# First feed-forward tiles prepared inside the attention layers, loads moved, eight staging slots

**Profile.** One profiled execution on the slowest core, in us unless ns is written; L12 is line 12 of the kernel. 1 busy time (PEld: TensorE's weight loads), 2 busy tenths in 40 slices (PEclk: granted clock), 3 DMA queues, 4 the chain that ended last, 5 costly groups with the idle time before them and its releaser, 6 DMA issues.

```text
span 1919.9 us, 31392 instructions; the slowest of 8 cores (1898.2 to 1919.9 us)
## 1 busy us (share of the span) xinstructions
PE 1625.5 (85%) x11044; PEld 933.7 (49%) x11044; DVE 1146.1 (60%) x2119; ACT 1005.9 (52%) x1360; POOL 219.3 (11%) x222
## 2 busy tenths in 40 slices
PE   2498846576389999999997988888978999999998
PEld 1365524344134445444445666665644454444444
DVE  3477556677266676666743554555566766657663
ACT  3487737567155455454545655555535554545543
POOL 1000000000121121111200111111111211112110
PEclk9799968779689999999998998999998999999999
DMA  9988336645771001011013111111220010110100
GB/s 173 263 259 270 116 110 195 186 142 199 178 119 45 35 32 45 23 45 43 25 36 89 35 65 57 67 67 57 97 102 23 23 45 23 45 45 23 45 17 29
DMA packets 59145, 167.53 MB, mean 87 GB/s; under 512 B 5984, under 2 KB 6240, under 8 KB 58992
## 3 DMA queue, kind: packets, MB, share of 16 engines
q1 hardware_dynamic: 50384, 148.22, 23.0%
q0 software_dynamic: 8608, 17.30, 5.7%
HBM read 149.25 MB, written 33.55 MB: 95 GB/s over the span
## 4 chain that ended last, share of the span: by engine, by line
PE 66%; DMA 11%; DVE 10%; issue 6%; ACT 4%; SPq 2%; POOL 1%; DVEq 0%; ACTq 0%; POOLq 0%
PE pb L643 23%; PE pb L630 23%; DMA r_hbm<-xt 3%; PE pb L698 3%; DMA w<-w_t 2%; DMA warena<-wv_t 2%; PE pbf L739 2%; PE pb L619 1%; PE pbf L619 1%; DMA xt<-r_hbm 1%; PE pb L739 1%; PE pbf L757 1%; PE pb L535 1%; PE pb L757 1%; DVE sa L1295 1%
## 5 line engine op out<-in xcount | busy, mean ns | idle before, releaser
L630 PE MATMUL pb<-w,xqT 128*128 128x512 fp8e4 x2048 | 473.1, 383 | 5.2 <-ACT xqT L1021 5.2
L643 PE MATMUL pb<-w,hqT 128*128 128x512 fp8e4 x2048 | 452.0, 379 | 0.0
L643 PEld LDWEIGHTS pb<-w,hqT 128*128 128x128 bf16 x2048 | 199.1, 98 | 234.4
L630 PEld LDWEIGHTS pb<-w,xqT 128*128 128x128 bf16 x2048 | 196.5, 99 | 222.7 <-issue 13.1
L1036 ACT ACTIVATE hbuf<-hbuf 128x1024 f32<-128x1024 f32 x128 | 134.6, 1051 | 121.3 <-DVE hbuf L1443 117.0
L1030 ACT ACTIVATE hqT<-pb,cst 128x1024 bf16<-128x1024 f16 x64 | 71.3, 1113 | 176.2 <-PE pb L619 176.2
L1443 DVE SCALAR_TENSOR_TENSOR hbuf<-pb,fx,b1r 128x512 f32<-128x512 f32 x128 | 94.4, 748 | 79.6 <-PE pb L630 77.1
L1041 ACT ACTIVATE sqjunk<-hbuf 128x1024 bf16<-128x1024 f32 x128 | 135.0, 1054 | 9.3 <-ACT hbuf L1036 0.4
L1443 DVE SCALAR_TENSOR_TENSOR hbuf<-pb,warena 128x512 f32<-128x512 f32 x128 | 94.4, 748 | 73.0 <-PE pb L630 70.7
L698 PE MATMUL pb<-xnT,warena 128*128 128x256 bf16 x1024 | 129.8, 290 | 4.7 <-ACT kT L1094 4.5
L698 PEld LDWEIGHTS pb<-xnT,warena 128*128 128x128 bf16 x1024 | 104.8, 104 | 24.3 <-issue 6.1
(11 more groups left out here) (241 smaller groups left out, 2441.7 us busy)
## 6 DMA issues: line engine op xcount, KB each, us to landing
w<-w_t SPq DMA_DIRECT2D x32, 1024.0 KB, 15.5
xt<-r_hbm SPq DMA_DIRECT2D x57, 512.0 KB, 4.0
w<-w_t SPq DMA_DIRECT2D x42, 512.0 KB, 5.9
r_hbm<-xt SPq DMA_DIRECT2D x37, 512.0 KB, 2.7
y<-xt SPq DMA_DIRECT2D x16, 512.0 KB, 2.9
stage<-w_t SPq DMA_DIRECT2D x14, 512.0 KB, 4.9
xt<-x SPq DMA_DIRECT2D x12, 512.0 KB, 4.9
warena<-w_t SPq DMA_DIRECT2D x8, 512.0 KB, 6.0
```

Of the source, the lines that this page charges most:

```text
L630: m = e.matmul(pb[cb % 4][:], xqT[:, 128 * ic:128 * ic + 128], W8[:, 4096 * cb + 512 * ic:4096 * cb + 512 * ic + 512], start=(ic == 0), st ...
L643: m = e.matmul(pb[4 + oh][:], hqT[:, 128 * hc:128 * hc + 128], W8[:, o:o + 512], start=(hc == 0), stop=(hc == 31))
```

**Old kernel.**

| what | value |
|---|---|
| time, median of 3 runs | 1922.27 us (1920.15 to 1928.9) |
| the profiled execution's own time | 1920.96 us |
| its span on the slowest core | 1919.9 us (all cores 1898.2 to 1919.9) |
| TensorE busy | 1625.5 us, 85% |
| VectorE busy | 1146.1 us, 60% |
| ScalarE busy | 1005.9 us, 52% |
| GpSimd busy | 219.3 us, 11% |
| share of TensorE in the chain that ended last | 66% |

**Task.**

```python
x = x + attn_a(layernorm(x))   # RWKV-like: k, v, r projections of x mixed with its predecessor, wkv scan, Wo
x = x + ffn(layernorm(x))
x = x + attn_b(layernorm(x))   # linear attention with exp features, chunks of 128
x = x + ffn(layernorm(x))      # the same w1, w2 again

def ffn(x, w1, b1, w2, b2):    # w1: 4096x1024, w2: 1024x4096
    h = bitlinear(x, w1, b1)
    h = gelu(h)
    return bitlinear(h, w2, b2)

def bitlinear(x, w, b):
    xn = rmsnorm(x)
    xq = activation_quant(xn)  # row-wise, 127 / max|x|, rounded
    wq = weight_quant(w)       # ternary: clip(round(w / mean|w|), -1, 1) * mean|w|
    return xq @ wq.T + b
```

**Modification.**

- Staging slots: halves 0 to 31 use eight slots (six in `w8`, two in the tile `stage`) where they used six; halves from 32 on keep their slots. `half_step`, which places each load in a group, follows from the slots by the same formula. The tile list of attention A has another order.
- First feed-forward layer, tile 0: its reload from DRAM, statistics, centring and scale are placed in group 7 of attention A, and its scaling to integers, transposes and evacuation at the end of attention A, ahead of the last two output blocks on TensorE.
- Tile 1 of both feed-forward layers: statistics, centring and scale stand ahead of the evacuations of tile 0 (they stood after the fourth); ScalarE scales it at its start, TensorE transposes it after the fourth hidden block of tile 0.
- The bias b1 of the first feed-forward layer is loaded in pieces during the last groups of attention A, as is b2.
- The four weight loads of attention B (GpSimd's queue) go out at tile 2 of the first feed-forward layer; they went out ahead of it.

```diff
--- before.py
+++ after.py
@@ -86,7 +86,8 @@
          ("sb", [16, 257], F32), ("den", [16, 256], F32), ("rcd", [16, 256], F32), ("rhi", [16, 256], BF16),
          ("rlo", [16, 256], BF16), ("headsum", [128, 128], BF16), ("headsel", [16, 1024], BF16),
          ("mixc", [128, 24], F32), ("dec", [128, 24], F32), ("decr", [16, 4], F32), ("ax", [128, 40], F32),
-         ("wacc", [128, 32], F32), ("onesw", [128, 128], F32), ("low", [128, 1024], FP8), ("stage", [128, 2048], F32)]
+         ("wacc", [128, 32], F32), ("stage", [128, 2048], F32), ("low", [128, 1024], FP8),
+         ("onesw", [128, 128], F32)]
 
 
 
@@ -198,8 +199,8 @@
 
     def half_slot(i):
         if i < 32:
-            return "d_st%d" % (i % 6), 8 + i % 6
-        if i < 52:
+            k = (8, 9, 10, 11, 12, 13, -1, -2)[i % 8]
+        elif i < 52:
             k = (-1, -2, 10, 11, 12, 13, -1, -2, 12, 13, -1, -2, 12, 13, -1, -2, 14, 15, -1, -2)[i - 32]
         else:
             k = (16, 17, 18, 19, -1, -2)[(i - 52) % 6]
@@ -287,6 +288,14 @@
                 load_whole(e, i)
             for i in halves[0:8]:
                 load_half(e, i)
+            if gg == 7:
+                e.dma_start(out=ident16[:], in_=dr["c_ident16"]).then_inc(S["d_fc"], 16)
+                e.wait_ge(S["v_mr"], 8)
+                e.dma_start(out=b2r[:], in_=dr["b2_rep"]).then_inc(S["d_fc"], 16)
+            if gg == 8:
+                e.wait_ge(S["v_g"], 32)
+                for j in range(3):
+                    load_bias(e, 0, j)
             if gg:
                 for t in (2 * gg - 2, 2 * gg - 1):
                     k = t % 6
@@ -295,6 +304,11 @@
                     if t + 6 < NCH:
                         e.wait_ge(S["d_r%d" % k], 16 * (t // 6 + 1))
                         e.dma_start(out=xa(t), in_=xv_[:, t + 6, :]).then_inc(S["d_x%d" % k], 16)
+                    if gg == 7:
+                        e.wait_ge(S["d_r%d" % k], 48)
+                        e.dma_start(out=xs(k), in_=r1v[:, k, :]).then_inc(S["d_xl%d" % k], 16)
+                    if t == 14:
+                        load_bias(e, 0, 3)
             for i in range(8 * gg + 11, min(8 * gg + 15, 32)):
                 load_whole(e, i)
             for i in halves[8:]:
@@ -307,10 +321,10 @@
                 e.wait_ge(S["v_m2"], k - 3)
                 e.dma_start(out=dst[:, n - 4, :], in_=xs(n)).then_inc(S["d_xs%d" % (n % 4)], 16)
                 e.wait_ge(S["d_xs%d" % (n % 4)], 16 * (k // 4 - f))
-            if n >= 4 or f == 0:
+            if n in (2, 3) and f == 0:
+                e.wait_ge(S["d_r%d" % n], 48)
+            if n >= 4 or n >= 2 and f == 0:
                 e.dma_start(out=xs(n), in_=src[:, n, :]).then_inc(S["d_xl%d" % (n % 4)], 16)
-            if n == 1 and f == 0:
-                ffn_bias(e, 0)
         for n in range(12, 16):
             e.wait_ge(S["v_m2"], 16 * f + n + 1)
             e.dma_start(out=dst[:, n, :], in_=xs(n)).then_inc(S["d_xs%d" % (n % 4)], 16)
@@ -323,16 +337,11 @@
                              (projf[0:64, :], "proj_t"), (projf[64:128, :], "proj_t")):
                     e.dma_start(out=o, in_=dr[i]).then_inc(S["d_bc"], 16)
 
-    def ffn_bias(e, f):
-        for j in range(4):
-            e.dma_start(out=b1s[f][:, 1024 * j:1024 * j + 1024],
-                        in_=dr["b1_rep"][:, 1024 * j:1024 * j + 1024]).then_inc(S["d_fb%d" % j], 16)
-        if f:
-            e.wait_ge(S["p_uf"], 120)
-        e.dma_start(out=b2r[:], in_=dr["b2_rep"]).then_inc(S["d_fc"], 16)
-        if f:
-            e.wait_ge(S["d_bs0"], 112)
-        e.dma_start(out=ident16[:], in_=dr["c_ident16"]).then_inc(S["d_fc"], 16)
+    def load_bias(e, f, j):
+        if f == 0 and j == 3:
+            e.wait_ge(S["p_wo"], 32)
+        e.dma_start(out=b1s[f][:, 1024 * j:1024 * j + 1024],
+                    in_=dr["b1_rep"][:, 1024 * j:1024 * j + 1024]).then_inc(S["d_fb%d" % j], 16)
 
     def attn_b_dma(e):
         def load_norm(t):
@@ -369,7 +378,12 @@
                 load_resid(2 * gg + 2)
             if gg == 6:
                 e.wait_ge(S["p_qk"], 64)
-                ffn_bias(e, 1)
+                for j in range(4):
+                    load_bias(e, 1, j)
+                e.wait_ge(S["p_uf"], 120)
+                e.dma_start(out=b2r[:], in_=dr["b2_rep"]).then_inc(S["d_fc"], 16)
+                e.wait_ge(S["d_bs0"], 112)
+                e.dma_start(out=ident16[:], in_=dr["c_ident16"]).then_inc(S["d_fc"], 16)
         e.dma_start(out=xs(1), in_=r3v[:, 1, :]).then_inc(S["d_xl1"], 16)
         store(15)
         for n in (2, 3):
@@ -377,9 +391,6 @@
 
     def sync_program(e):
         attn_a_dma(e)
-        e.wait_ge(S["v_ready"], 1)
-        for k in range(4):
-            e.wait_ge(S["d_r%d" % k], 48)
         ffn_stream(e, 0, r1v, r2v)
         attn_b_dma(e)
         ffn_stream(e, 1, r3v, yv)
@@ -392,11 +403,6 @@
             e.dma_start(out=W[:, 8192 * wi:8192 * wi + 8192].rearrange("p (a o) -> p a o", o=C),
                         in_=dr[nm].rearrange("(a p) o -> p a o", p=128)).then_inc(S[sem], 16)
         attn_a_gpsimd(e)
-        for j in range(4):
-            e.wait_ge(S["d_fb%d" % j], 16)
-        for wi, nm in enumerate(BW):
-            e.dma_start(out=W[:, 8192 * wi:8192 * wi + 8192].rearrange("p (a o) -> p a o", o=C),
-                        in_=dr[nm].rearrange("(a p) o -> p a o", p=128)).then_inc(S["d_bw"], 16)
         x_roots(e, 0, 0)
         ffn_gpsimd(e, 0)
         attn_b_gpsimd(e)
@@ -455,11 +461,14 @@
 
         fx = fxs[f]
         e.wait_ge(S["d_fc"], 32 * f + 32)
-        add_bias(16 * f)
         for n in range(16 * f, 16 * f + 16):
             if n % 16 < 15:
                 x_roots(e, f, n + 1)
-                add_bias(n + 1)
+            add_bias(n)
+            if n == 2:
+                for wi, nm in enumerate(BW):
+                    e.dma_start(out=W[:, 8192 * wi:8192 * wi + 8192].rearrange("p (a o) -> p a o", o=C),
+                                in_=dr[nm].rearrange("(a p) o -> p a o", p=128)).then_inc(S["d_bw"], 16)
             o = 32 * (n % 2)
             e.wait_ge(S["v_ms"], n + 1)
             e.tensor_tensor(out=fx[:, o + 24:o + 25], in0=fx[:, o + 23:o + 24], in1=cst[:, 2:3], op=Alu.pow)
@@ -527,7 +536,9 @@
             if i == 0:
                 e.wait_ge(S["v_g"], 4 * gg + 4)
             for half in range(2):
-                if i == 0:
+                if t == 14 and half == 0:
+                    e.wait_ge(S["a_xt"], 1)
+                elif i == 0:
                     e.wait_ge(S["v_res"] if gg else S["a_axt"], 4 * gg - 1 + half if gg else 3 + half)
                 else:
                     e.wait_ge(S["a_axt"] if gg < 6 else S["v_res"], 2 * gg + 5 + half if gg < 6 else 2 * t - 1 + half)
@@ -589,6 +600,9 @@
             e.wait_ge(S["v_p"], 4 * gg + 3)
             proj(2, g["xr"], 3, pb[2], "p_r")
             inverse_rows(gg, 3)
+        e.wait_ge(S["d_fc"], 32)
+        e.wait_ge(S["v_res"], 27)
+        q_transposes(e, 0)
         output(14)
         output(15)
 
@@ -645,9 +659,6 @@
             if k == 3:
                 m.then_inc(S["p_m2"], 1)
 
-        if f == 0:
-            e.wait_ge(S["d_fc"], 32)
-            q_transposes(e, 0)
         for n in range(16 * f, 16 * f + 17):
             first, last = n % 16 == 0 and n < 16 * f + 16, n == 16 * f + 16
             if not last:
@@ -657,12 +668,14 @@
                     h_transposes(n - 1, (1, 2, 4, 5).index(cb))
                 if not last:
                     hidden_block(n, cb)
+                if first and cb == 3:
+                    q_transposes(e, n + 1)
             if not first:
                 if (n - 1) % 16 > 0:
                     e.wait_ge(S["v_m2"], n - 1)
                 for k in range(3):
                     output_block(n - 1, k)
-            if n < 16 * f + 15:
+            if not first and n < 16 * f + 15:
                 q_transposes(e, n + 1)
             if last and f == 0:
                 e.wait_ge(S["a_ht"], 64)
@@ -1005,6 +1018,8 @@
             tanh_r(gg, 3)
             quant(gg, 7)
         quant(8, 0)
+        x_quant(e, 0)
+        xq_evac(e, 0)
 
     def x_quant(e, n):
         fx, o = fxs[n // 16], 32 * (n % 2)
@@ -1041,12 +1056,11 @@
             e.activation(g["sqjunk"][:], hb[:, 1024 * j:1024 * j + 1024], Act.Square,
                          accum_out=fx[:, o:o + 1]).then_inc(S["a_hs"], 1)
 
-        if f == 0:
-            x_quant(e, 0)
-            xq_evac(e, 0)
         for n in range(16 * f, 16 * f + 17):
             first, last = n % 16 == 0 and n < 16 * f + 16, n == 16 * f + 16
-            if not first:
+            if first:
+                x_quant(e, n + 1)
+            else:
                 h_evac(n - 1, 0)
                 h_evac(n - 1, 1)
             if not last:
@@ -1060,10 +1074,13 @@
                 h_evac(n - 1, 3)
             if not last:
                 square(n, 1)
-                for j in (2, 3):
-                    gelu(n, j)
-                    square(n, j)
```

(26 more changed lines are left out.)

**Forecast.** The prediction took TensorE to bound the feed-forward layers, with the change acting where it stands still. Gains of 17 (start), 12 (tile 1) and 10 us (weight preparation) summed to 39 us, 1922 to 1883 us, range 1866 to 1903.

**Outcome.** Change in run time: -1.1%.

With the change the kernel takes 1904.1 us, before it 1922.3 us (medians of 3 runs each), 18.2 us less; the ratio is 0.9893, 95% interval 0.9874 to 0.9912. It is 1.1% faster, about half of the 39 us forecast. The profiled execution took 1905.75 us, its span on the slowest core 1904.7 us (core 6 now, core 1 before).

The account below looks back on a forecast made before the run.

Parts of the forecast that it names:

- the three terms of the sum, 17 + 12 + 10 = 39 us: Net gains forecast: 17 us at the first feed-forward layer's start, 12 for tile 1, 10 for attention A's weight preparation.
- The gap at the first feed-forward layer, 28 us, goes.: Last residual of attention A to first hidden block: nearly all 28 us of store, reload, bias loads and tile 0 preparation go.
- Group 7 gives 11 us back (7 of waiting, 4 of work).: Attention A, group 7: tile 0's statistics ahead of the third numerators wait about 7 us for store and reload, cost 4.
- 17 us would be left of the start.: Start of the first feed-forward layer: the 28 us gap less about 11 us lost in group 7 leaves 17 us.
- Tile 1 gives 6 us in each layer, 12 in all.: Both feed-forward layers: early tile 1 saves 6 us each, as the transposes still wait for the quantised hidden tile.
- Two more slots give 15 us, of which halves 32 and 33 take 5 back.: Attention A: slots carry ScalarE over waits of groups 4 and 5, perhaps 15 us; halves 32, 33 wait, net 10.
- Slower because the reload holds the kernel for 40 us.: Group 7: late reload holds VectorE and last halves 40 us or more, slots bring nothing; about 1935 us; chance slower 0.02.

**Why the forecast had the direction right and the size wrong.**

Main cause of the measured 1.1%: the first hidden block of the first feed-forward layer no longer waits for a store, a reload, bias loads and the preparation of tile 0 (37.0 to 10.1 us from the last gate of attention A, mean of the 8 cores, -26.9 us), and 17.1 us of that come back in group 7 of attention A (47.8 to 64.9 us), because the preparation was put on VectorE's critical path there, behind the landing of a store. Eight slots add 3 to 5 us, tile 1 2 to 4 us. Of the three terms of the sum, 17 + 12 + 10 = 39 us, the stretches show 9.8, 2.3 and 3.4: each had its sign right and was too large.

**The gap at the first feed-forward layer, 28 us, goes.** Right: 26.9 us. No run put the bias loads or the reload back alone, so how this divides between them is not shown; in the chain of waits of the kernel before, two of its longest pieces are the store and the landing of a small constant that was issued behind the bias loads:

```profile
491.24 3.88 DMA r_hbm<-xt
...
498.52 11.03 DMA ident<-c_ident
```

**Group 7 gives 11 us back (7 of waiting, 4 of work).** The mechanism was right, the size too small: 17.1 us. Between the second and the third gate (the four products `gT` on VectorE that end the quarters of a group) it took 21.5 us instead of 6.6. The store went out behind six halves of 512 KB and b2, and was found landed 9.3 us later, the reload took 4 us more; VectorE idled 9.4 us on one core where 7 were forecast. The 7 us are near the medians over the whole kernel before, 2.7 us for a store and 4.0 us for a reload, and leave out what lies ahead in the queue. With the reload left out (tile 12's rows in its place) the two gates were 14.2 us apart, with VectorE's part moved behind the last gate 6.6 us again. VectorE's own work was sized rightly, 4.2 us between these gates; the scale of tile 0, ahead of the fourth gate, cost another 1.4 us (8.3 instead of 6.9), and 0.8 us came ahead of the second gate. TensorE waited for the numerators and ScalarE for TensorE in turn.

**17 us would be left of the start.** 9.8 us were left (26.9 less 17.1). The prediction had a second omission, which the first one hid, and did not price the order on TensorE at all: the transposes of tile 0 stand ahead of the last output blocks, and hang on ScalarE, which first has to finish the last halves. In the kernel as changed most of this lies under group 7's own delay. With VectorE's part moved out of group 7 it showed at once: TensorE idled 17.8 us ahead of the transposes, the first hidden block came 22.0 us after the last gate and the kernel took 1899.9 us; with the transposes behind the output blocks as well it was 16.6 us and 1894.3 us.

**Tile 1 gives 6 us in each layer, 12 in all.** This was the step that was furthest off: the first layer became 2.7 us shorter, the second 0.4 us longer, and with tile 1 alone put back to its old places the kernel took 1908.0 us, 3.9 more. The prediction saw that tile 1's first hidden block follows the end of tile 0's by 10.5 us (1437.3 to 1447.8 us) and counted 6 of them. I had asked when TensorE gets tile 1, but the first transposes of the hidden tile wait for the whole chain of tile 0 (evacuations, GELU, maximum, quantising) on VectorE and ScalarE, and the change puts tile 1's statistics in front of that chain instead of inside it. In the second layer the timeline of the kernel before, core 1, reads:

```profile
1423.29 13.98 PE L630 MATMUL pb<-w,xqT 128*128 128x512 fp8e4 x64
...
1425.29 0.75 DVE L1443 SCALAR_TENSOR_TENSOR hbuf<-pb,warena 128x512 f32<-128x512 f32 x1 [1.05 <-PE pb L630]
...
1445.31 1.01 PE L600 MATMUL pb<-ident,xq 128*128 128x128 f16 x8 [8.05 <-ACT xq L1014]
...
1451.21 1.06 PE L619 MATMUL pb<-ident,hq 128*128 128x128 f16 x8
```

and that of the kernel after, core 1:

```profile
1394.18 7.07 PE L644 MATMUL pb<-w,xqT 128*128 128x512 fp8e4 x32
...
1399.24 2.33 POOL L460 TENSOR_TENSOR xt<-xt,b2r 128x1024 f32<-128x1024 f32 x1
1399.85 1.74 DVE L1430 SCALAR_TENSOR_TENSOR warena<-warena 128x1 f32<-128x1 f32 x1 [0.17 <-DVE warena L1424]
...
1402.55 0.75 DVE L1462 SCALAR_TENSOR_TENSOR hbuf<-pb,warena 128x512 f32<-128x512 f32 x1 [0.25 <-DVE warena L1439]
```

Before, the first evacuation came 2.0 us after the first hidden block (1423.29) and the first transposes of the hidden tile 27.9 us after it. Now the evacuations start 8.4 us after the first hidden block (1394.18 to 1402.55), and the first transposes of the hidden tile come 27.2 us after it:

```profile
1421.41 1.01 PE L633 MATMUL pb<-ident,hq 128*128 128x128 f16 x8 [5.06 <-DVE hq L1495]
```

TensorE's wait was moved, not removed. Before, it idled 8.05 us for tile 1 (1445.31) and 1.5 us more for its evacuation; now it idles 4.0 us around tile 1's transposes and 5.06 us for the hidden tile (1421.41), 9.1 us in all instead of 9.6.

Of those 8.4 us, 1.6 are a hold that the change made itself by a new order on GpSimd, which stands in the diff but neither in the list of changes nor in the prediction: GpSimd adds the bias of tile 0 (1399.24, 2.33 us) while VectorE wants to finish tile 1's scale, and VectorE's one-column operation of 0.16 us takes 1.74. With GpSimd's old order alone put back the first transposes of the hidden tile came 23.8 us after the first hidden block in the first layer instead of 26.0 (before the change 29.5) and 24.1 us in the second instead of 27.2 (before 27.8); the layers took 1.3 and 3.0 us less, and the kernel 1899.2 us. Against the kernel before the two layers are then 6.6 us shorter and not 2.3: this order had taken 4.3 us of what the early tile 1 gives, and the rest of the 12 us is put down to the chain of tile 0, though no run changes that chain alone.

**Two more slots give 15 us, of which halves 32 and 33 take 5 back.** The net 10 us was too much: groups 4 to 6 of attention A became 3.4 us shorter, and with six slots put back alone they took 4.2 us more than with eight, and the kernel 1909.1 us, 5.0 more. The waits themselves fell by more than forecast: ScalarE waited for halves for 2.7 us in group 4 instead of 11.6 and for 13.6 us in group 5 instead of 26.6, and in group 6 for 21.9 us instead of 15.1, of which 5.7 are for halves in the two slots of `stage`, near the 5 us forecast for halves 32 and 33 (means of the 8 cores). The step that failed is the one from ScalarE's wait to the kernel's time. In group 4 TensorE waited for ScalarE's `th` for 0.8 us instead of 7.7, but for VectorE instead: for the mixed rows `xr` 21.2 us instead of 17.3, for the numerators `pn` 5.8 us instead of 1.4. The group became 1.9 us longer, and with six slots these waits are back (`th` 7.5, `xr` 17.9, `pn` 0.8 us). Group 5 became 8.8 us shorter, group 6 3.5 us longer. Why VectorE comes later in group 4 was not tried.

**Slower because the reload holds the kernel for 40 us.** The way was real, its size, 17.1 us, was under half of that, and the kernel ended faster.

Open: the first four groups became 2.3 us longer, with six slots as well (229.8 us), so not through the slots; no run tells whether the new order of tiles in memory or chance between runs did it. The mean of the cores (-14.2) and the medians (-18.2) differ by 4 us; the executions of one kernel differ by that much, and how far the cores of the profiled ones lie apart hardly changed (21.7 and 22.9 us).

**What to carry to other kernels.**

Work that is moved to fill a gap must not be placed on an engine's in-order program ahead of the chain that ends its stage: here 27 us of gap were closed and 17 us opened by a statistic that waited for a store and a reload, and moving it and the transposes behind that chain gave 10 us more (1904.1 to 1894.3 us). Price a store that is read back by what lies ahead of it in the queue (9.3 us here behind six halves, 4.9 us for the next store, behind none), not at its landing time in a quiet stretch. A wait that goes on one engine is worth only as much as the others really wait for that engine: ScalarE waited 15 us less in three groups, and they became 3.4 us shorter. And where a first tile has to go through a long chain, ask what the chain's last consumer waits for; getting the second tile ready early is worth little if its preparation stands ahead of the first tile's chain. And read an order that a diff changes on a side engine too: here GpSimd's cost 4 us of the gain.

**What the runs showed of the hardware.**

A large elementwise operation on GpSimd held a one-column operation on VectorE until it ended. In the kernel after, GpSimd's bias addition ran from 1399.24 to 1401.57 us and VectorE's operation from 1399.85 to 1401.59; in the first layer, on the same core, GpSimd's from 506.40 to 508.74 and VectorE's from 507.02 to 508.76. The median over 32 tiles was 1.74 us instead of 0.16, 47 us of VectorE's busy time on each core, nearly all of it off the critical path. It was held in 30 of the 32 tiles on every core, and each of these 240 operations ended 14 to 21 ns after GpSimd's. In the kernel before, VectorE's evacuations, with one input in PSUM and one in SBUF, ran beside the same bias addition at their usual 0.75 us. The Trainium skill, "SBUF — State Buffer", section "SBUF: two separate sides", says that VectorE and GpSimd share a pair of ports that is "an exclusive lock, not a bandwidth split", which a VectorE operation with two SBUF inputs needs against a GpSimd operation that reads SBUF, and that the one that comes second is blocked to the end of the other. By that rule the held operation, with its two inputs in SBUF, ends when GpSimd's does, and an evacuation from PSUM is free: the trace agrees, to 0.02 us, and with GpSimd's addition placed behind it the operation took 0.16 us again.

A store, a wait for it and a reload of the same size took 13.5 us behind six halves in the queue (460.69 to 474.15 us, core 1), although the medians over the kernel for the two are 2.7 and 4.1 us. With nothing but the reload ahead of it, the next store was found landed after 4.9 us (470.44 to 475.38 us). That the six halves are what slows the first store is inferred from this; no run took them away. The Trainium skill, "DMA: Bandwidth & Descriptors", section "Two DMAs through the same engine are not ordered", says that the issuing engine has to wait for the first transfer's semaphore before it issues one that reads what the first writes. The kernel does so, and the trace shows the price: SyncE stood still until 470.03 us, and what came behind it in its program, the last halves of w2, went out late (481.32 us, 17.4 us after the second gate, where in the kernel before they went out 5.9 us after it).
